# First selective scan: part of the second half's preparation moved from VectorE to ScalarE and GpSimd, with a third buffer for B

## What was changed

For both halves the sum 1 + exp(-|x|) is made by ScalarE. For the second half, ScalarE makes the casts of the three-part split, VectorE keeps its two subtractions and the first instruction of the correction, and GpSimd makes the correction's subtraction and the last addition of delta. `b_sb` and `dbu` get a third buffer; ScalarE's copy of B stands at n + 2 in its loop, where it stood at n + 1. TensorE's program is not changed.

```diff
-        b_sb = s.sb("b_sb", [P, 2, HALF])
-        dbu = s.sb("dbu", [P, 2, 2, HALF])
+        b_sb = s.sb("b_sb", [P, 3, HALF])
+        dbu = s.sb("dbu", [P, 3, 2, HALF])
...
             def exponentials(h):
                 a.wait_ge(abs_ready, 2 * h + 2)
                 nc.scalar.activation(t_exp[:, :, columns(h)], t_one[:, :, columns(h)], ACT.Exp, scale=-1.0).then_inc(exp_ready, 1)
+                a.wait_ge(exp_ready, h + 1)
+                nc.scalar.activation(t_one[:, :, columns(h)], t_exp[:, :, columns(h)], ACT.Identity, bias=c.ones[:, 0:1]).then_inc(one_ready, 1)
...
             def copy_b(n):
                 a.wait_ge(b_in_psum, n + 1)
-                if n >= 2:
+                if n >= 3:
                     a.wait_ge(first_dbu, 1)
-                    wait(a, dbu_ready, n - 2)
-                nc.scalar.copy(b_sb[:, n % 2, :], c.bank[:, B0, :]).then_inc(b_copied, 1)
+                    wait(a, dbu_ready, n - 3)
+                nc.scalar.copy(b_sb[:, n % 3, :], c.bank[:, B0, :]).then_inc(b_copied, 1)
+
+            def cast_parts():
+
+                nc.scalar.copy(bc[:, columns(1)], raw[:, :]).then_inc(cast_ready, 1)
+
+            def cast_rests():
+                a.wait_ge(rest_ready, 1)
+                nc.scalar.copy(bc[32:64, columns(1)], rest[32:64, :])
+                nc.scalar.copy(mid[64:96, :], rest[64:96, :]).then_inc(cast_ready, 1)
...
             zero_first(1)
             copy_b(2)
             decays(1)
+            copy_b(3)
             exponentials(1)
+            a.wait_ge(bc_ready, 1)
+            a.wait_ge(raw_ready, 1)
             for n in range(2, STEPS):
-                if n + 1 < STEPS:
-                    copy_b(n + 1)
+                if n + 2 < STEPS:
+                    copy_b(n + 2)
                 decays(n)
+                if n == 3:
+                    cast_parts()
+                if n == 5:
+                    cast_rests()
                 if n == STATES - 4:
                     logarithm(1, gates if load else None)
...
             def inputs(n):
 
-                h, r = n // STATES, n % 2
+                h, r = n // STATES, n % 3
                 pool.wait_ge(b_copied, n + 1)
                 pool.wait_ge(du_ready, h + 1)
-                wait(pool, scanned, n - 1)
+                wait(pool, scanned, n - 2)
...
+            def fix_relu(h):
+                cs = columns(h)
+                pool.wait_ge(error_ready, 1)
+                pool.wait_ge(relu_ready, 2 * h + 2)
+                nc.gpsimd.tensor_tensor(relu[:, :, cs], relu[:, :, cs], t_exp[:, :, cs], ALU.subtract).then_inc(relu_fixed, 1)
+
+            def finish_delta(h):
+                cs = columns(h)
+                pool.wait_ge(relu_fixed, 1)
+                pool.wait_ge(ln_ready, h + 1)
+                nc.gpsimd.tensor_tensor(delta[:, :, cs], relu[:, :, cs], t_ln[:, :, cs], ALU.add).then_inc(delta_ready, 1)
...
+                if n == STATES - 4:
+                    fix_relu(1)
+                if n == STATES - 3:
+                    finish_delta(1)
                 if n == STATES - 2:
                     multiply_du(1)
...
-            def add_one(h):
+            def correct(h):
 
                 cs = columns(h)
-                v.wait_ge(exp_ready, h + 1)
-                nc.vector.tensor_scalar(t_one[:, :, cs], t_exp[:, :, cs], 1.0, None, ALU.add).then_inc(one_ready, 1)
                 v.wait_ge(one_ready, h + 1)
-                chain.done(nc.vector.scalar_tensor_tensor(t_exp[:, :, cs], t_one[:, :, cs], 1.0, t_exp[:, :, cs],
-                                                          ALU.subtract, ALU.subtract))
-                chain.done(nc.vector.tensor_tensor(relu[:, :, cs], relu[:, :, cs], t_exp[:, :, cs], ALU.subtract))
+                ins = nc.vector.scalar_tensor_tensor(t_exp[:, :, cs], t_one[:, :, cs], 1.0, t_exp[:, :, cs], ALU.subtract, ALU.subtract)
+                if h:
+                    ins.then_inc(error_ready, 1)
+                else:
+                    chain.done(ins)
+                    v.wait_ge(relu_ready, 2)
+                    chain.done(nc.vector.tensor_tensor(relu[:, :, cs], relu[:, :, cs], t_exp[:, :, cs], ALU.subtract))
+
+            def take_rest():
+
+                v.wait_ge(cast_ready, 1)
+                nc.vector.tensor_tensor(rest[:, :], raw[:, :], bc[:, columns(1)], ALU.subtract).then_inc(rest_ready, 1)
+
+            def take_last_part():
+                v.wait_ge(cast_ready, 2)
+                nc.vector.tensor_tensor(bc[64:96, columns(1)], rest[64:96, :], mid[64:96, :], ALU.subtract).then_inc(bc_ready, 1)
...
-                                             flat(dbu[:, r, :, :]), 0.0, ALU.mult, ALU.add).then_inc(scanned, 1)
+                                             flat(dbu[:, n % 3, :, :]), 0.0, ALU.mult, ALU.add).then_inc(scanned, 1)
...
-                if n == 4:
-                    v.wait_ge(raw_ready, 1)
-                    take_bc(1, raw[:, :])
-                if n == 6:
-                    add_one(1)
-                if n == STATES - 3:
-                    finish_delta(1)
+                if n == 5:
+                    take_rest()
+                if n == 7:
+                    take_last_part()
+                if n == 9:
+                    correct(1)
```

More of the change, by code:

```diff
@@ L317, in ssm_stage @@
         sz_ready, abs_ready = s.sem("sz_ready"), s.sem("abs_ready")
+        cast_ready, rest_ready, error_ready, relu_fixed = s.sem("cast_ready"), s.sem("rest_ready"), s.sem("error_ready"), s.sem("relu_fixed")
         b_in_psum, c_in_psum, b_copied = s.sem("b_in_psum"), s.sem("c_in_psum"), s.sem("b_copied")
@@ L662, in _ @@
                                         ALU.mult).then_inc(diag_ready, 1)
-            add_one(0)
+            correct(0)
             finish_delta(0)
```

## The program it belongs to

```python
x_dbl = jnp.einsum('ke,bel->bkl', x_proj_w, u)
dt_lo, Bm, Cm = x_dbl[:, :DR], x_dbl[:, DR:DR + DS], x_dbl[:, DR + DS:]    # DS = 16 states
delta = jax.nn.softplus(jnp.einsum('er,brl->bel', dt_proj_w, dt_lo) + dt_proj_b[None, :, None])
A = -jnp.exp(A_log)
def step(state, xs):
    d_t, B_t, C_t, u_t = xs
    dA = jnp.exp(d_t[..., None] * A)
    state = state * dA + (d_t * u_t)[..., None] * B_t[:, None, :]
    y_t = jnp.einsum('ben,bn->be', state, C_t)
    return (state, y_t)
```

## The kernel as it stood

| what | value |
|---|---|
| median of 3 runs | 1223.97 us (1222.12 to 1227.27) |
| the profiled execution's own time | 1223.36 us |
| span of the profile | 1221.4 us |
| first selective scan, scan 0 to the start of scan 31 | 34.21 to 160.30 us of the span |
| VectorE busy, 100 to 155 us | 53.42 us of 55.00 |
| GpSimd busy, 100 to 155 us | 39.76 us |
| TensorE busy, 100 to 155 us | 40.78 us at a mean granted clock of 0.94 |
| ScalarE busy, 100 to 155 us | 26.97 us |

### Its profile

The page is one execution under the profiler, slowest core; times in us unless marked ns, Lnnn a source line. Parts: engine busy times, 40 slices in busy tenths (PEclk is TensorE's granted clock), DMA queues, the critical chain, the costliest instruction groups (busy, mean ns, idle before and its releaser), DMA issues. The chain is left out here.

```text
span 1221.4 us, 16561 instructions
## 1 busy us (share of the span) xinstructions
PE 915.2 (75%) x4944; PEld 662.2 (54%) x4954; DVE 948.2 (78%) x1620; ACT 605.6 (50%) x1206; POOL 573.4 (47%) x423
## 2 busy tenths in 40 slices
PE   6566757999977999999999665576777724675645
PEld 2122235877776988988988342343444423464413
DVE  6898986888855788888888779989999827365665
ACT  5545526232336787787786362244433212454435
POOL 0676622554535554554553113677777730355022
PEclk8688986999997999999999766878888966787857
DMA  3000033111101000000000310333334430000001
GB/s 90 1 1 0 1 96 149 43 34 43 34 5 52 27 14 26 26 13 26 26 13 2 104 41 5 74 78 85 88 87 90 104 65 9 0 1 1 5 1 35
DMA packets 38467, 48.63 MB, mean 40 GB/s; under 512 B 6464, under 2 KB 31056, under 8 KB 37680
## 3 DMA queue, kind: packets, MB, share of 16 engines
q1 hardware_dynamic: 32272, 39.62, 10.6%
q0 software_dynamic: 6144, 8.39, 4.2%
HBM read 40.40 MB, written 7.60 MB: 39 GB/s over the span
## 5 line engine op out<-in xcount | busy, mean ns | idle before, releaser
L1467 POOL TENSOR_TENSOR mix_dbu<-mix_du,mix_b_sb 128x1024 f32<-128x1024 f32 x31 | 87.2, 2813 | 44.9 <-ACT mix_b_sb L1377 41.8
L2023 POOL TENSOR_TENSOR attn_k<-attn_kg,attn_rk 128x512 fp32r<-128x512 f32 x32 | 41.3, 1290 | 127.9 <-ACT attn_rk L1933 112.0
L562 POOL TENSOR_TENSOR ssm_dbu<-ssm_du,ssm_b_sb 128x1024 f32<-128x1024 f32 x31 | 73.1, 2359 | 60.1 <-ACT ssm_b_sb L505 37.1
L254 PE MATMUL bank<-moe_xt,moe_w1s 128*128 128x512 f32 x288 | 75.4, 413 | 7.7 <-ACT moe_act L839 7.7
L627 DVE TENSOR_TENSOR_SCAN ssm_state<-bank,ssm_dbu 128x1024 f32<-128x1024 f32 x32 | 73.1, 2286 | 10.3 <-ACT bank L495 7.7
L1479 POOL DMA_INDIRECT sum_rows<-mix_y,mix_row x32 | 54.5, 1704 | 52.5 <-ACT mix_y L1393 38.4
L866 ACT CAST moe_hid<-moe_scaled 128x512 fp32r<-128x512 f32 x48 | 28.4, 620 | 97.8 <-DVE moe_scaled L982 97.8
L1224 PE MATMUL bank<-mix_prod,ident 128*128 128x512 f32 x128 | 75.8, 724 | 0.0
L1549 DVE TENSOR_TENSOR_SCAN mix_state<-bank,mix_dbu 128x1024 f32<-128x1024 f32 x32 | 73.1, 2283 | 2.8 <-POOL mix_dbu L1467 2.7
L1953 ACT ACTIVATE attn_probs<-bank,attn_shift,attn_rq 128x256 f32<-128x256 f32 x128 | 71.4, 566 | 4.9 <-DVE attn_shift L2072 3.1
L254 PEld LDWEIGHTS bank<-moe_w2s,moe_hid 128*128 128x128 f32 x576 | 72.2, 192 | 1.9
(11 more groups left out here) (391 smaller groups left out, 2676.0 us busy)
## 6 DMA issues: line engine op xcount, KB each, us to landing
mix_gu<-in_gu SPq DMA_DIRECT2D x32, 256.0 KB, 3.4
moe_w<-in_w SPq DMA_DIRECT2D x24, 256.0 KB, 2.6
attn_wqkv<-in_wqkv SPq DMA_DIRECT2D x16, 256.0 KB, 2.7
mix_down<-in_down SPq DMA_DIRECT2D x32, 128.0 KB, 2.1
moe_wraw<-in_up SPq DMA_DIRECT2D x2, 1024.0 KB, 12.7
moe_wraw<-in_down SPq DMA_DIRECT2D x2, 1024.0 KB, 14.5
attn_wo<-in_wo SPq DMA_DIRECT2D x16, 128.0 KB, 2.5
X<-in_x SPq DMA_DIRECT2D x2, 512.0 KB, 6.0
```

Source lines behind the costliest of these rows:

```text
L254: ins = nc.tensor.matmul(out, x(i), y(j), start=not into and first and n == 0, stop=into or (last and n == len(terms) - 1), skip_group_che ...
L562: nc.gpsimd.tensor_tensor(dbu[:, r, :, :], du[:, :, columns(h)], b_sb[:, r, :].unsqueeze(1).to_broadcast([P, 2, HALF]), ALU.mult).then_inc ...
L1467: nc.gpsimd.tensor_tensor(dbu[:, r, :, :], du[:, :, columns(h)], b_sb[:, r, :].unsqueeze(1).to_broadcast([P, 2, HALF]), ALU.mult).then_inc ...
```

## Expected

VectorE paced the loop before; the two-step chain was to limit it after. The first half's gain is eaten, the second half loses 7 us, and the clock would add 1 to 3: 1232.5 us, 80% range 1226 to 1240.

## Measured

New time over old: 1.0195, so slower.

The changed kernel took 1247.70 us (median of 6) against 1223.42 us before: a ratio of 1.0195, 95% interval 1.0171 to 1.0219, so about 2% slower. One execution of the changed kernel took 2945 us; it counts in the median and is left out of the ratio as disturbed.

The account below looks back on a forecast made before the run.

Parts of the forecast that it names:

- the chain that it forecast: Scan, weighting, TensorE's sums, copy, decay, next scan: 7.73 us over two steps instead of 9.9 us of room over three.
- six instructions less on it: Second half's work taken off VectorE's path: six instructions put at 8 us, the two dearest 2.46 and 2.25 us.
- ScalarE's wait inside its two casts: Next decay is issued only after VectorE's subtraction, two casts and a copy: an estimated 3 us given back.
- the term for TensorE's clock: A lower TensorE clock, as its sums get sparser, would add 1 to 3 us.
- The chain eats the gain and scan 16 starts about as before: First half of the scan: the chain's waits cancel the gain from the moved work, leaving scan 16's start about unchanged.
- ScalarE's logarithm and gates: They already stalled a scan for 3.16 us and now start later; no size was given for the increase.
- the forecast's 0.55 us a step: Second half: some 13 steps, at 3.87 us a step under the chain, cost 0.55 us more each, 7 us in all.

## Looking back

### Why the prediction was wrong on the size

The prediction was 1232.5 us (range 1226 to 1240) against 1223.97 before; the kernel took 1247.7. The direction held, and so did the chain that it forecast; it put 8.5 us on a change that cost 24.

**The main cause.** ScalarE's copy of B was moved one step ahead in its program, and TensorE's program, which makes that B only after the sums of an earlier step, was not. ScalarE runs in order, so the decay behind the copy waits too, and the next scan waits for the decay: VectorE stood idle 38.0 us before its scans, against 10.3 before. With the copy alone put back to its old place, and all else of the change kept, the kernel took 1211.07 us, 0.9902 of before (0.9878 to 0.9926). With the copy and the third buffers alone, and no work moved, it took 1245.08 us, 1.0171 of before (1.0125 to 1.0218). The rest of the change gains; this one move takes more than that back.

**What held.**

- It was reckoned that VectorE paced the loop before, that six instructions less on it would be worth about 8 us, and that ScalarE's wait inside its two casts would give back 3: 5 us net. The wait measured 3.41 us, and with the copy put back the first half took 68.19 us instead of 75.02, 6.8 us net.
- The chain of two steps was forecast at 7.73 us, by adding rows from one scan's start to the next but one. It measured 7.80 us in the loops of the changed kernel at the upper clock that nothing else disturbed (scan 15 to 17 and 22 to 24), against 6.63 for two unhindered steps.

**What failed: the term for TensorE's clock.** It was put at 1 to 3 us. The granted clock by stretch, first of before (first and second half of the scan), then of the second half after:

```profile
60.00:109.00 49.00, 29.93 (x60) 11.15 (x60) 44.17 (x28) 25.39 (x37) 33.42 (x18) 0.83 0.00 0
109.00:160.00 51.00, 36.27 (x92) 13.64 (x92) 50.93 (x33) 25.73 (x44) 34.70 (x15) 1.00 0.00 0
```

```profile
118.00:186.00 68.00, 43.92 (x92) 16.37 (x92) 51.41 (x33) 25.73 (x43) 32.21 (x14) 0.87 0.00 0
```

In the second half the mean granted clock fell from 1.00 to 0.87, because TensorE now stands idle in each loop until the weighting is done (2.17 to 3.33 us there, 0.99 before). At the lower of the two levels (1.2 GHz) the four sums take up to 3.62 us instead of 1.88, and they lie on the chain. In this half, pairs of steps whose sums took 2.65 to 3.38 us took 9.15 to 9.50 us, and the pair whose sums took 1.88 us took 7.80. With four filler matmuls of zero weights in each step, where TensorE waits, the kernel took 1240.46 us: the clock was 1.00 between scan 18 and scan 29, and that stretch took 42.72 us instead of 48.47, so 5.75 us are the clock's in these eleven steps.

In the first half the clock was low before the change too (0.83 from 60 us on, 0.80 after), and sums of 3.62 us stand in the trace of before:

```profile
65.63 3.62 PE L395 MATMUL bank<-ssm_prod,ident 128*128 128x512 f32 x4
```

There the chain of three steps had hidden them; the chain of two does not. Three loops that waited on the chain took 9.93, 9.17 and 9.93 us, together 5.6 us above 7.80. The filler did not raise the clock there (0.79), so this part is read from rows and not shown by a run. The clock is then worth an estimated 11 us where 1 to 3 were put.

The step itself was wrong in kind: the sums' 1.88 us was read from a stretch in which TensorE was granted 1.00, and taken over to a first half that already ran below it and to a loop that would leave TensorE waiting. In the second half the chain made the wait, the wait lowered the clock, and the clock made the chain longer. The Trainium skill, on its page "TensorE: Matmul & The Clock Gate" in the section "HAM oscillation — how this bites in real kernels", describes this for a loop that waits on DMA: the wait between two bursts of matmuls sends TensorE back to the lower rate, burst after burst. The trace agrees, with 3.62 and 1.88 us for the same sums within 10 us; here the wait is for other engines.

**What failed: the first half.** "The chain eats the gain and scan 16 starts about as before" was reckoned with loops of 7.73 us; scan 16 came 9.0 us later in its half (84.02 against 75.02). Against the kernel with the copy put back (68.19) the earlier copy cost 15.8 us there. Scan by scan, about 9 us of it are waits of the chain. Another 3.9 us stand where two VectorE instructions ran into GpSimd: the correction took 3.28 us (1.46 before), the subtraction of the split 2.69 (0.93 before); with the copy put back they took 1.36 and 0.72 us. And 2.8 us stand at the scan behind ScalarE's logarithm and gates, a stall that the prediction named without a price: it waited 5.29 us, 3.16 before, and 2.48 with the copy put back. The chain had used up the lead that ScalarE had over VectorE: the decay ahead of the logarithm ended 0.2 us before its scan began, where it had ended 2.3 us before it.

**What was left out: the half boundary.** Scan 16 to 18 took 13.01 us instead of 8.00, 5 us more. There the gating of the first half (1.26 us on VectorE) and the start of the second half's sums (2.55 us on TensorE) stand in the same chain ahead of the spread of B:

```profile
124.87 1.26 DVE L691 TENSOR_TENSOR ssm_yz<-bank,ssm_sz 128x512 f32<-128x512 f32 x2
126.05 1.21 DVE L682 TENSOR_TENSOR ssm_prod<-ssm_state,bank 128x1024 f32<-128x1024 f32 x1
126.19 2.55 PE L380 MATMUL bank<-ssm_U,ssm_diagD 128*128 128x512 f32 x4 [2.45 <-DVE ssm_yz L691]
...
129.20 0.58 ACT L509 COPY ssm_b_sb<-bank 128x512 f32<-128x512 f32 x1 [6.74 <-PE bank L385]
...
131.18 2.29 DVE L674 TENSOR_TENSOR_SCAN ssm_state<-bank,ssm_dbu 128x1024 f32<-128x1024 f32 x1 [3.92 <-ACT bank L499]
```

Before the change these two steps took 1.37 us more than 6.63, about VectorE's gating (1.29 us there); the start of the sums (1.98 us) was hidden in the step of slack that the chain had. Without slack what either engine does once is added to the wait.

**The sum.** The forecast had nothing for the first half, nothing for the boundary, and 7 us with 1 to 3 for the clock behind it. Measured, 9.0 in the first half, 5.0 at the boundary and 12.0 to scan 29 make 26.0 us, of which later stages gave 3.3 back in the profiled executions (22.7 us of span). Of the 12.0, 6.3 are the chain at the upper clock (42.72 less 36.44) and 5.75 the clock; the forecast's 0.55 us a step was right for the former.

**What stays open.** The stages after the first scan differ between the profiled kernels by some microseconds though no code differs there: a later stage, whose tiles are named mix, took 325.8 us from its layer norm to the next before, 323.9 after and 320.3 with the copy put back. So of the 13 us that the kernel with the copy put back gained, 8.2 stand at the first scan's end (1.4 of them already at its start), and most of the rest in this stage, for a reason that was not looked into.

### What to carry to other kernels

A deeper buffer does not help by itself: asking earlier on an in-order engine, for something that another engine makes no earlier, puts a wait in front of everything behind it. Whether it gains once TensorE's spread is moved ahead with the copy was not tried. Count a loop's chain across engines in steps, scan to scan, and compare the chain divided by the steps that it spans with the pace of the slowest engine; going from three steps to two (9.9 us of room to 6.63) turned 7.7 us from hidden into the limit. If the new loop leaves TensorE waiting, or a stretch of the trace already shows matmuls at the lower clock, reckon its terms at that clock too.

### What the hardware showed that was not expected

A VectorE instruction with two inputs in SBUF can wait for a GpSimd instruction that is already running, and the other way round. The subtraction of 96 x 512 took 2.69 us when it began 0.2 us after a GpSimd multiplication of 2.33 us, and 0.72 us where it began first, and then GpSimd's instruction behind it took 1.70 us instead of 1.21. The Trainium skill, page "SBUF — State Buffer", section "Who interferes with whom", says that the order of issue decides which of the two blocks; these rows agree.

Four filler matmuls a step brought the granted clock from 0.86 to 1.00 in the second half, and left it as it was in the first (0.80 and 0.79). What tells the two stretches apart was not tried.
